# Attention over a graph with routed experts: one accumulator bank per block instead of two, and a fourth slot for scores and probabilities

**Profiler page.** How to read it: one execution, slowest core, us unless ns; L and a number is a source line. 1 busy time by engine, 2 the same in 40 slices (tenths; PEclk the granted TensorE clock), 3 DMA queues, 4 the chain that set the end, 5 groups by cost and what they waited for, 6 DMA issues and landing times.

```text
span 548.4 us, 15637 instructions
## 1 busy us (share of the span) xinstructions
PE 481.8 (88%) x4631; PEld 416.8 (76%) x4631; DVE 423.7 (77%) x1193; ACT 339.9 (62%) x802; POOL 281.5 (51%) x345
## 2 busy tenths in 40 slices
PE   6765899999999999999999999978999999999970
PEld 4543799988888888878878788857888788888850
DVE  3896579988989889898988988864777667777626
ACT  3797676666566666666666666403777677777630
POOL 6896005436163351724517245152777777777740
PEclk9999799999999999999999999998999999999995
DMA  8990766574745638335263429413333333322129
GB/s 335 218 150 0 296 230 255 213 251 144 290 144 206 225 143 317 142 131 194 87 250 116 152 82 405 156 42 75 90 90 85 86 91 86 82 53 54 34 72 303
DMA packets 44554, 87.40 MB, mean 159 GB/s; under 512 B 6683, under 2 KB 36728, under 8 KB 39788
## 3 DMA queue, kind: packets, MB, share of 16 engines
q1 hardware_dynamic: 38668, 79.89, 45.1%
q0 software_dynamic: 5344, 6.91, 4.0%
q10 hardware_dynamic: 512, 0.23, 0.1%
HBM read 74.14 MB, written 16.96 MB: 166 GB/s over the span
## 4 chain that ended last, share of the span: by engine, by line
DVE 29%; PE 23%; issue 20%; POOL 17%; DMA 3%; DVEq 3%; SPq 2%; POOLq 1%; ACT 1%; ACTq 0%
PE acc L733 8%; POOL xs L508 7%; DVE plo L1004 6%; DVE big L943 5%; PE route L746 4%; PE score L746 3%; PE score L725 2%; POOL yt L541 2%; POOL w_sb L461 2%; PE score L621 2%; DVEq L322 2%; SPq L396 2%; DVE w_sb L978 1%; DVE w_sb L972 1%; POOL g_sb L481 1%
## 5 line engine op out<-in xcount | busy, mean ns | idle before, releaser
L848 ACT ACTIVATE p<-score 128x512 f32<-128x512 f32 x169 | 101.0, 597 | 102.3 <-PE score L621 89.8
L621 PE MATMUL score<-big 128*128 (+1 forms) x1014 | 159.4, 275 | 0.0
L639 PE MATMUL acc<-fx,phi 128*128 128x257 f16 x676 | 131.7, 275 | 10.3 <-DVE plo L1004 9.5
L541 POOL DMA_INDIRECT yt<-big x115 | 112.5, 978 | 44.2 <-ACT big L897 22.9
L1004 DVE TENSOR_TENSOR plo<-p,phi 128x512 f16<-128x512 f32 x169 | 120.5, 714 | 15.7 <-ACT phi L849 11.6
L641 PE MATMUL acc<-fx,plo 128*128 128x129 f16 x676 | 122.6, 220 | 0.0
L849 ACT ACTIVATE phi<-score 128x512 f16<-128x512 f32 x169 | 100.2, 593 | 0.0
L618 PE MATMUL score<-idm,big 128*128 128x128 bf16 x676 | 93.9, 221 | 0.0
L621 PEld LDWEIGHTS score<-big 128*128 128x128 f16 x1014 | 85.3, 99 | 4.5
L639 PEld LDWEIGHTS acc<-fx,phi 128*128 128x128 f16 x676 | 65.8, 97 | 29.9 <-DVE plo L1004 12.2
L481 POOL TENSOR_TENSOR g_sb<-g_sb,guard 128x256 f32<-128x256 f32 x12 | 7.3, 612 | 143.4 <-DVE guard L1026 143.4
(11 more groups left out here) (136 smaller groups left out, 698.5 us busy)
## 6 DMA issues: line engine op xcount, KB each, us to landing
big<-adj_in SPq DMA_DIRECT2D x26, 1664.0 KB, 7.0
w_sb<-w_in SPq DMA_DIRECT2D x8, 1032.0 KB, 8.7
big<-xs SPq DMA_DIRECT2D x115, 65.0 KB, 1.9
xs<-padrow SPq DMA_DIRECT2D x1, 4160.0 KB, 30.2
big<-w_in SPq DMA_DIRECT2D x1, 3328.0 KB, 10.4
w_sb<-yt SPq DMA_DIRECT2D x4, 512.0 KB, 6.1
yt<-big POOLq DMA_INDIRECT x115, 2.2
big<-w_in SPq DMA_DIRECT2D x1, 1664.0 KB, 13.3
```

The lines of the kernel that those rows point to most:

```text
L541: pool.indirect_dma_start(out=yt[:, :], out_offset=bass.IndirectOffsetOnAxis(ap=xg[:, c, D:D + 1].bitcast(i32), axis=0), in_=ys[:, c, :], ...
L621: last = mm(o, qk[:, a, cols], qk[:, c, ds(b * 256, 256)], start=False, stop=(n == 2 and j == 1), skip_group_check=True)
L639: mm(acc[odd][:, i, 0:FXC], phi[:, r, w], fx[:, t, :], start=(t == 0), stop=False, skip_group_check=True)
L848: A(p32[:, r, :], score[r][:, :], ACT.Exp)
```

**Old kernel.**

| what | value |
|---|---|
| median of three runs | 549.94 us (547.5 to 550.8) |
| the profiled execution | 550.21 us, span 548.4 us |
| TensorE matmul busy | 481.8 us (88%) |
| VectorE busy | 423.7 us (77%) |
| ScalarE busy | 339.9 us (62%) |
| GpSimd busy | 281.5 us (51%) |

**Computes.**

```python
f = layernorm(x)                                   # 3327 x 128, float32
Qn = cos_normalize(f @ Wq.T); Kn = cos_normalize(f @ Wk.T)
att = softmax(where(adj > 0, Kn @ Qn.T, -9e15), axis=1)
prop = att @ f                                     # f itself for a row without neighbours
x1 = x + 0.5 * prop + 0.5 * f
z = layernorm(x1)
logits = z @ Wr + br
gates, experts = softmax(top2(logits)), top2_indices(logits)
out = x1 + sum over the two experts e of gate_e * (relu(z @ W1[e] + b1[e]) @ W2[e] + b2[e])
```

**Patch.** The features' low and high share were summed in separate PSUM columns (257 columns per row tile, so two banks per block) and added on VectorE in two steps. Now both are summed in the same 129 columns, by three matmuls instead of two, and the accumulator of a block fits one bank. Of the two banks that this frees, one becomes a fourth score bank; the other, `spare`, is used in the setup and in the expert tiles. `p32`, `phi` and `plo` get a fourth slot. The slots are taken in an order with a period of two blocks (26 steps): five rounds of four, two rounds of three. TensorE makes the scores of step k + 3 before it accumulates step k. On VectorE, one pair of operations that added the second share (L1039) goes, and what follows it in the routing moves from steps 3 and 4 to steps 2 and 3.

```diff
--- before.py
+++ after.py
@@ -39,6 +39,8 @@
 W1C = HID + 2
 FXC = 2 * D + 1
 LOOP_LINKS = 30
+SLOTS = (0, 1, 2, 3) * 5 + (0, 1, 2) * 2
+CREDIT = 7
 X_CHUNKS = ((0, 4), (4, 10), (10, 18), (18, TILES))
 CHUNKS = ((0, 8), (8, 16), (16, 22), (22, TILES))
 BIG = 3 * NPAD * 2
@@ -101,9 +103,9 @@
         ss = setup_store(PAIRS, 4)
         ssm = setup_store(PAIRS, 4)
         rn = setup_store(PAIRS, 4)
-        p32 = sb("p32", [P, 3, 512], fp32)
-        phi = sb("phi", [P, 3, 512], fp16)
-        plo = sb("plo", [P, 3, 512], fp16)
+        p32 = sb("p32", [P, 4, 512], fp32)
+        phi = sb("phi", [P, 4, 512], fp16)
+        plo = sb("plo", [P, 4, 512], fp16)
         pay = sb("pay", [P, 2, 2, 2, ROW], fp32)
         c_all = sb("c_all", [P, 2, 2, N_EXP], bf16)
 
@@ -129,7 +131,6 @@
         guard = sb("guard", [P, 2], fp32)
         den = sb("den", [P, 2, 2], fp32)
         g_sb = sb("g_sb", [P, 3, 2, D], fp32)
-        v_sb = sb("v_sb", [P, 2, D], fp32)
         st2 = sb("st2", [P, 2, 6], fp32)
         mv2 = sb("mv2", [P, 2, 2], fp32)
         ve2 = sb("ve2", [P, 2], fp32)
@@ -154,7 +155,7 @@
         ntf, cin, cex, ind, ind2, junk, ends, last_row = (gf[:, n * N_EXP:(n + 1) * N_EXP] for n in range(8))
         cnti, nti = (gf[:, n * N_EXP:(n + 1) * N_EXP].bitcast(i32) for n in (8, 9))
         tv = sb("tv", [P, 4], fp32)
-        table = sb("table", [1, 2 * P], i32)
+        table = plo[0:1, 0, :].bitcast(i32)
 
         combt = gf[0:N_EXP, 0:4 * P].rearrange("p (s u n) -> p s u n", s=2, u=2)
 
@@ -162,7 +163,7 @@
         xt = p32f[:, 0:2 * P].rearrange("p (s n) -> p s n", s=2)
         w1s = p32f[:, 2 * P:2 * P + 2 * W1C].rearrange("p (s n) -> p s n", s=2)
         ht = p32f[:, 6 * P + 4:10 * P + 4].rearrange("p (s h n) -> p s h n", s=2, h=2)
-        w2s = phi[:, :, :].rearrange("p r n -> p (r n)").bitcast(fp32).rearrange("p (s n) -> p s n", s=3)
+        w2s = phi[:, 0:3, :].rearrange("p r n -> p (r n)").bitcast(fp32).rearrange("p (s n) -> p s n", s=3)
 
         rings = big[:, 5 * NPAD:]
         xg = rings[:, 0:RING * ROW].rearrange("p (s n) -> p s n", s=RING)
@@ -176,20 +177,22 @@
         yt = scratch("yt", YT_ROWS, D)
 
 
-        score = [ctx.enter_context(nc.psum_tensor(f"score{i}", [P, 512], fp32)) for i in range(3)]
-        acc = [ctx.enter_context(nc.psum_tensor(f"acc{i}", [P, 2, 512], fp32)) for i in range(2)]
+        score = [ctx.enter_context(nc.psum_tensor(f"score{i}", [P, 512], fp32)) for i in range(4)]
+        acc = [ctx.enter_context(nc.psum_tensor(f"acc{i}", [P, 2, 256], fp32)) for i in range(2)]
+        spare = ctx.enter_context(nc.psum_tensor("spare", [P, 512], fp32))
         route = ctx.enter_context(nc.psum_tensor("route", [P, 512], fp32))
 
         ftp = [score[0], score[1]]
-        qkp = [acc[0][:, 0, :], acc[0][:, 1, :]]
-        qtp = [acc[1][:, c, :].bitcast(fp16).rearrange("p (u q n) -> p u q n", u=2, q=4) for c in range(2)]
+        accf = [a[:, :, :].rearrange("p i n -> p (i n)") for a in acc]
+        qkp = [accf[0], spare[:, :]]
+        qtp = [a.bitcast(fp16).rearrange("p (u q n) -> p u q n", u=2, q=4) for a in (accf[1], route[:, :])]
 
         xtp = [score[0], score[1]]
-        hp = [[acc[0][:, 0, :], acc[0][:, 1, :]], [acc[1][:, 0, :], acc[1][:, 1, :]]]
+        hp = [[accf[0], accf[1]], [spare[:, :], score[3][:, :]]]
         yp = [score[2], route]
 
         cbp = [score[0], score[1]]
-        b2p = [acc[c // 2][:, c % 2, :] for c in range(4)]
+        b2p = [accf[0], accf[1], spare[:, :], score[3][:, :]]
 
 
         x_in_s = [sem(f"x_loaded{c}") for c in range(len(X_CHUNKS))]
@@ -206,7 +209,6 @@
         bn_s = sem("x_row_stats")
         hi_s = sem("high_parts_made")
         half_s = sem("first_choice_added")
-        v_s = sem("low_share_added")
         st2_s = sem("x1_row_stats")
         tix_s = sem("choices_found")
         lgb_s = sem("logits_biased")
@@ -277,7 +279,7 @@
 
 
         def slot(b_odd, k):
-            return (k + b_odd) % 3
+            return SLOTS[b_odd * PAIRS + k]
 
         def since(b_odd, k):
             n = 1
@@ -610,7 +612,7 @@
                         pe.wait_ge(mask_s, 2)
                 elif k == 0:
                     pe.wait_ge(mask_s, b * 2 + 2)
-                pe.wait_ge(exp_s, p - since(odd, k) + 4)
+                pe.wait_ge(exp_s, p - since(odd, k) + (1 + CREDIT))
                 for j in range(2):
                     o = score[r][:, 256 * j:256 * j + 256]
                     cols = slice((2 * k + j) * P, (2 * k + j + 1) * P)
@@ -636,9 +638,11 @@
                     t = 2 * k + j
                     for i in range(2):
                         w = slice(256 * j + P * i, 256 * j + P * i + P)
-                        mm(acc[odd][:, i, 0:FXC], phi[:, r, w], fx[:, t, :],
-                           start=(t == 0), stop=False, skip_group_check=True)
-                        last = mm(acc[odd][:, i, D:FXC], plo[:, r, w], fx[:, t, D:FXC],
+                        mm(acc[odd][:, i, 0:D + 1], phi[:, r, w], fx[:, t, D:FXC],
+                           start=(t == 0 and i == 0), stop=False, skip_group_check=True)
+                        mm(acc[odd][:, i, 0:D], phi[:, r, w], fx[:, t, 0:D],
+                           start=False, stop=False, skip_group_check=True)
+                        last = mm(acc[odd][:, i, 0:D + 1], plo[:, r, w], fx[:, t, D:FXC],
                                   start=False, stop=(t == TILES - 1), skip_group_check=True)
                 last.then_inc(pv_s, 1)
 
@@ -682,15 +686,16 @@
 
             setup_rounds(((-1, transpose_f), (2, first_scores), (2, transpose_qk), (-1, project)))
             scores(0, 0, 1)
+            scores(0, 0, 2)
 
             def body(b, odd, routed=True, ahead=True):
                 for k in range(PAIRS):
                     if routed:
                         route_step(b - 1, 1 - odd, k)
-                    if k + 2 < PAIRS:
-                        scores(b, odd, k + 2)
+                    if k + 3 < PAIRS:
+                        scores(b, odd, k + 3)
                     elif ahead:
-                        scores(b + 1, 1 - odd, k + 2 - PAIRS)
+                        scores(b + 1, 1 - odd, k + 3 - PAIRS)
                     accumulate(b, odd, k)
 
             body(0, 0, routed=False)
@@ -700,7 +705,7 @@
                     body(it * 2 + u, u)
             body(BLOCKS - 1, 0, ahead=False)
             pe.wait_ge(accread_s, BLOCKS - 1)
-            idle = acc[1][:, 0, 0:2 * P], id16[:, :], fx[:, 0, 0:2 * P]
+            idle = acc[1][:, 0, :], id16[:, :], fx[:, 0, 0:2 * P]
             stay_awake(*idle, 40)
             for k in range(PAIRS):
                 route_step(BLOCKS - 1, 0, k)
@@ -794,7 +799,7 @@
             act.dma_start(br[:, :], br_in[:, :]).then_inc(w_in_s, 16)
             act.dma_start(b2[:, :], b2_in[:, :]).then_inc(w_in_s, 16)
 
-            act.sem_inc(exp_s, 3)
+            act.sem_inc(exp_s, CREDIT)
             act.sem_inc(xt_s, 2)
             act.sem_inc(h0_s, 2)
 
@@ -844,7 +849,7 @@
                 p = b * PAIRS + k
                 r = slot(odd, k)
                 act.wait_ge(score_s, p + 1)
-                act.wait_ge(pv_s, p - since(odd, k) + 4)
+                act.wait_ge(pv_s, p - since(odd, k) + (1 + CREDIT))
                 A(p32[:, r, :], score[r][:, :], ACT.Exp)
                 A(phi[:, r, :], score[r][:, :], ACT.Exp).then_inc(exp_s, 1)
 
@@ -929,7 +934,7 @@
                 ins.then_inc(chain_s, 1)
                 dve.wait_ge(chain_s, count[1] + count[0])
 
-            dve.sem_inc(pv_s, 3)
+            dve.sem_inc(pv_s, CREDIT)
             for credit in (h1_s, hp_s, yp_s):
                 dve.sem_inc(credit, 2)
             V.memset(fx[:, :, 2 * D:FXC], 1.0)
@@ -1000,7 +1005,7 @@
             def low(b, odd, k):
                 p = b * PAIRS + k
                 r = slot(odd, k)
-                dve.wait_ge(exp_s, p + 4)
+                dve.wait_ge(exp_s, p + (1 + CREDIT))
                 V.tensor_tensor(plo[:, r, :], p32[:, r, :], phi[:, r, :], ALU.subtract).then_inc(lo_s, 1)
 
 
@@ -1020,11 +1025,11 @@
                 a = acc[odd]
                 tiles = ds(e * 2, 2)
                 if k == 0:
-                    dve.wait_ge(pv_s, e * PAIRS + (PAIRS + 3))
-
-                    link(V.tensor_scalar(den[:, 0, :], a[:, :, 2 * D], 0.0, 0.5, ALU.is_le, ALU.mult))
+                    dve.wait_ge(pv_s, e * PAIRS + (PAIRS + CREDIT))
+
+                    link(V.tensor_scalar(den[:, 0, :], a[:, :, D], 0.0, 0.5, ALU.is_le, ALU.mult))
                     V.tensor_scalar(guard[:, :], den[:, 0, :], 0.5, None, ALU.add).then_inc(den_s, 1)
-                    link(V.tensor_scalar(den[:, 1, :], a[:, :, 2 * D], 1e-30, 2.0, ALU.max, ALU.mult))
+                    link(V.tensor_scalar(den[:, 1, :], a[:, :, D], 1e-30, 2.0, ALU.max, ALU.mult))
                     link(V.reciprocal(den[:, 0, :], den[:, 1, :]))
                 if k == 2 and last_block:
                     dve.wait_ge(pstep_s, e * 4 + 2)
@@ -1036,22 +1041,16 @@
```

(12 more changed lines are left out.)

**Forecast.** The prediction took a ring between VectorE and GpSimd, not TensorE, as the bound. From 549.9 us it subtracted 2.5 for the look-ahead and 0.7 for the last routing and end blocks: 546.7 us, range 542.5 to 551.0.

**Outcome.** Change in run time: -0.83%.

The changed kernel takes 544.69 us (median of six runs, 543.84 to 545.96), against 549.9 us before (547.5 to 550.8). The ratio is 0.9917, 95% interval 0.9898 to 0.9937: faster by 0.8%. The profiled execution took 544.40 us, with a span of 542.5 us.

What follows compares the result with a forecast made beforehand.

Steps and rivals of the forecast that it cites:

- The ring as the bound: Attention blocks: VectorE and GpSimd, not TensorE, set the 23.30 us period, in legs of 10.24 and 13.06 us.
- The removed pair only makes VectorE wait longer: Inside GpSimd's leg: removing 0.60 us per block only lengthens VectorE's payload wait, about 2.1 us instead of 1.50.
- a larger gain: GpSimd's scatters would have to shorten as VectorE's work beside them thins; no size given.
- The look-ahead gives 2.5 us: VectorE's exponential waits and block turns, 2.1 and 1.5 us over ten blocks: at most 3.6 us, 2.5 counted.
- a few tenths: First and last blocks may smooth out by a few tenths of a microsecond.
- TensorE's split does not take over: TensorE: 52 more starts per block fit in 9.5 us of low-part waits unless each costs over 18 ns.
- the rival of a slower kernel: TensorE: repeated weight loads show at 30 ns each, 1.6 us per block, 557 us; slower by over 1%: 0.09.
- The last routing loses 0.60 us: Last routing, which runs alone: it loses the removed pair's 0.60 us if that is on the path.

**Why the prediction came out right, and which of its steps did not.**

**The main cause of the outcome.** The kernel went from 549.9 to 544.69 us, mainly because GpSimd's scatters of rows were held less often by VectorE. In the attention blocks a ring of VectorE and GpSimd sets the period: guard (a small VectorE result that releases GpSimd), scaling of the residual, four scatters, scale of the layernorm, payload (the scaled rows, by VectorE), the rest of VectorE's list, next guard. The change took 0.44 us from GpSimd's part of it in each of ten periods, 10.24 to 9.80 us, because the scatters were held less by VectorE: 5.82 to 5.36 us for the four. The shorter VectorE list moved against them, so that the second began under the row statistics (0.98 us) and no longer under a low part (1.27 us). A low part is VectorE's subtraction of the half-precision exponentials from the exact ones. Another 1.38 us came from the look-ahead in the last attention block (20.61 to 19.23 us; with three slots and two steps of look-ahead put back it took 20.71 us). With VectorE's list alone put back into its old order, with a dead pair in the removed pair's place, the scatters took 5.74 us again and the ratio to the kernel before was 0.9979 (0.9965 to 0.9994), against 0.9917 (0.9898 to 0.9937) with the whole change.

The Trainium skill says, in "SBUF — State Buffer", section "Who interferes with whom", that a VectorE instruction with two SBUF inputs contends with a GpSimd instruction that reads SBUF. In its section "SBUF: two separate sides" it adds that the one that starts first gets the shared ports for its whole length, and that the other blocks fully. The trace agrees in kind: the low part has two inputs in SBUF, and the second and third scatters of the kernel before, which began under one, were held by 0.30 and 0.44 us. The 18 scatters that began with 0.22 or 0.23 us of a row statistics left, which has one input, were not held (0.97 or 0.98 us). The section "Who interferes with whom" also reports that `tensor_tensor` was not seen to stall a DMA; here the low part is one, and the indirect scatter was stalled by it, so the measurement decides.

**The ring as the bound: right.** The forecast took the period apart into 10.24 and 13.06 us and named GpSimd's scatters as the reason of VectorE's 1.50 us of idle time. With the layernorm's scale moved ahead of the scatters in the changed kernel's GpSimd list and nothing else changed, the kernel took 533.65 us, ratio 0.9719 (0.9698 to 0.9741), and the chain of waits that ends last went over to TensorE.

**The removed pair only makes VectorE wait longer, 2.1 us in place of 1.50: wrong.** VectorE waited 1.51 us. The step took GpSimd's 10.24 us as fixed, although the trace of the kernel before had four scatters of 1.70, 1.27, 1.41 and 1.44 us that do the same work. Instructions that do the same and last differently are held by something, and a shift of that something changes them. The forecast did name shorter scatters as what a larger gain would need, but gave it no place in the sum: this was the missing term. In the traces it is 10 times 0.44 = 4.4 us. By the times of whole kernels the shorter list with the fused columns, at three slots and two steps of look-ahead, gave 0.36% or 2.0 us, where the forecast had nothing for it inside the blocks.

**The look-ahead gives 2.5 us, in VectorE's waits for exponentials and at the turn of a block: the size came out, the place did not.** On top of the shorter list the look-ahead gave 0.47%, 2.6 us (0.9964 to 0.9917); with the old VectorE order in place it gave 0.2%, 1.2 us, and in the trace the time from first to last guard fell by 2.45 us (272.94 to 270.49 us). But the forecast read 2.1 us of waits for exponentials as spread over ten blocks, and all of the 2.1 us lay in the last attention block, which has no mask conversions. There they fell to 0.4 us, and that block became 1.38 us shorter, where the forecast had a few tenths for it. The 1.5 us at the turn of a block did not move at all. In the ten blocks the look-ahead paid by keeping off a wait that the kernel before did not have, as the next paragraph tells. That these came to about 2.5 us is luck.

**The two parts need each other, which the forecast did not see.** The fused columns with the shorter list alone gave 0.9964 (0.9948 to 0.9981), the look-ahead with the old list 0.9979 (0.9965 to 0.9994), together 0.9917 (0.9898 to 0.9937): 0.36% and 0.21% against 0.83%. These intervals by themselves leave room for the two simply to add up. The traces do not: from first to last guard they are 2.25 and 2.45 us shorter than the kernel before, and the whole change is 6.02 us shorter. The reason that the trace suggests is that without the look-ahead the shorter list runs into a wait of 0.52 us for exponentials ahead of step 5, in each of the ten periods, and the leg from guard to payload is 9.99 us and not 9.80.

**TensorE's split does not take over: right, though it is not free.** The forecast had no cost for it as long as a start stayed under 18 ns, and for the rival of a slower kernel 30 ns per repeated weight load, a figure that no run shows. From the first product of an accumulation to the next scores the kernel before takes 0.671 us in the median of the 93 steps between 110 and 330 us that scores follow at once, the changed one 0.690 us in the median of 97, both at the full granted clock of 1.00 (the 2.4 GHz level). One step of each:

```profile
204.04 0.27 PE L639 MATMUL acc<-fx,phi 128*128 128x257 f16 x1
...
204.71 0.28 PE L618 MATMUL score<-idm,big 128*128 128x128 bf16 x2
```

```profile
202.76 0.22 PE L641 MATMUL acc<-fx,phi 128*128 128x129 f16 x1
...
203.45 0.27 PE L620 MATMUL score<-idm,big 128*128 128x128 bf16 x2
```

That is 19 ns for four more matmuls and loads, about 5 ns each and 0.25 us per block. It fits into TensorE's waits for low parts here (8.2 us in all after the change). With the scatters moved, where the chain goes over to TensorE, it would no longer be hidden; no run tried that.

**The last routing loses 0.60 us: it lost that on its leg, not on the whole.** Guard to payload went from 4.75 to 4.11 us, but from the last guard to the end of the span it is 193.3 us against 193.8, 0.4 us less.

The forecast of 546.7 us was thus 2.0 us above the 544.69 measured, about what the shorter list gave by itself: the term of the scatters was missing, and the look-ahead's was of the right size for reasons that did not hold.

**What to carry to other kernels.**

Where several instructions of one kind with the same shape differ in length in a trace (here 0.97 to 1.70 us), list what the other engine was doing at each one's start before treating their sum as fixed. If they lie on the critical ring, moving the other engine's list can be worth as much as removing work. When VectorE waits for GpSimd in every block, look at the order of GpSimd's list first: what VectorE waits for should stand ahead of what nobody waits for. When a table of waits covers several stages, look where in the span each wait lies before spreading it over the blocks: here all four waits for exponentials were in the last one. A gain that hangs on start times within some tenths of a microsecond is fragile, and a forecast of it should be made from start times and given a wide range.

**What the runs showed of the hardware that I had not expected.**

- An indirect scatter of GpSimd that began 0.18 to 0.19 us ahead of the end of a VectorE low part was in five of ten cases held on through the mask conversion and the second low part behind it, 2.58 us in place of 1.24 us, and ended 0.85 us behind that low part. The other five began as close to the end. Adding 0.5 us of dead VectorE work per block could so shorten a period's GpSimd leg to 9.74 us or lengthen it to 10.78 us, and single runs of that kernel lay between 547.7 and 553.5 us.
- The hold is not explained in full. With the fused columns and the shorter list alone the fourth scatter began 0.02 us after the start of a mask conversion that lasted 1.07 us, and took only 1.18 us. With the scatters moved behind the layernorm's scale, some scatters with 0.18 and 0.36 us of a low part left took 1.23 and 1.42 us, which is a hold of 0.08 or 0.09 us more than the time left, and not of 0.12 us less. Which of two instructions that begin together goes first was not tried.
- Splitting a matmul of 257 columns into 129 and 128 on the same weights, with their load repeated, cost TensorE 19 ns per step of four more matmuls (0.671 to 0.690 us, medians of 93 and 97 steps at the full granted clock), about 5 ns per matmul.
